# Reordering the first stages of a decoder layer on eight cores around each core's own tokens

## The chip, the cores and the metric

The kernel runs on all 8 NeuronCores of one Trainium2 chip. The cores do not talk to each other: each computes 32 of the 256 tokens of each of the 4 sequences. The metric is device microseconds of the slowest core. "Tensor engine" is PE in the profile, PEld its weight loads, "VectorE" DVE, "ScalarE" ACT, "GpSimd" POOL, and SP the engine that issues the loads.

## The reference, cut to what matters

One decoder layer with three parts, all in float32: a Mamba-2 style mixer, a mixture of experts chosen by token number, and a linear attention with a router. The change touches the mixer alone:

```python
def _ssm(x, W_in, conv_w, dt_bias, A_log, D, norm_w, W_out):     # x is the layer norm of the input
    zxbcdt = x @ W_in.T
    z, xBC, dt_raw = ...                                          # 512, 768 and 64 columns
    xBC = _causal_conv_silu(xBC, conv_w)                          # 4 taps back in time, then silu
    xs, Bh, Ch = ...                                              # 64 heads of 8; 128 and 128 columns
    dt = jax.nn.softplus(dt_raw + dt_bias)
    cum = jnp.cumsum(dt * -jnp.exp(A_log), axis=2)
    ...                                                           # y[i] = sum over j <= i of C[i].B[j]
    y = (Yd + Yoff) + D[None, None, :, None] * xs                 #   exp(cum[i] - cum[j]) dt[j] xs[j]
    yz = y * (z * jax.nn.sigmoid(z))
    yn = yz * jax.lax.rsqrt(jnp.mean(yz * yz, axis=-1, keepdims=True) + EPS) * norm_w
    return yn @ W_out.T
```

## The kernel before, in words

Each core loads, for each of the 4 batches, the 256 tokens that end with its own 32 (`x_all[:, b]`, two tiles of 128 tokens x 256 channels), zero where there is no past. It computes the mixer's output for the 128 own tokens (4 batches x 32) from the 224 past tokens of each batch and from the own ones. The program is written out by hand for each engine, and the order of the statements in an engine's block is the order in which the engine runs them; a semaphore wait stops that engine's queue alone. Every float32 matmul of the program is two rows (two passes) in the trace.

Front stage, per batch `b`: layer norm statistics on VectorE (`token_stats`), 1/sigma on ScalarE (`deviation`), normalising (`normalised` on VectorE; for batch 1 ScalarE does it with `shift`), four transposes on the tensor engine (`transpose_h`), and a copy to SBUF as `hT` on ScalarE (`turned`, which counts up `hT_sb`). As soon as `hT` of batches 0 and 1 is there, two of the ten channel units (B and the first 128 of xs) are projected for one batch at a time (`first_channels`) and convolved: the last tap by ScalarE out of PSUM (`first_tap_of_first`), taps 1 to 3 by VectorE (`tap_of_first`).

Second stage: step sizes (`step_sizes`, then softplus as abs, relu, exp and ln, an add and a product on GpSimd, which give `dt_heads` and `dta_heads`), all six channel groups of the own tokens (`own_channels`, `own_first_tap`, 18 instructions of `own_tap`, silu), the decay scan over the past (`dta_from`), its exponent times dt (`w_heads`), turned by `past_weights` and copied as `w_past`; the exponents of the own tokens (`exponents`, `ex_slot`, `ex_own`); the gate `z`; and the remaining past units 2 to 9 (`past_channels(n)`, `first_tap(n)`, `unit_tap(n, tap)`, `unit_silu(n)`), each of which needs one of three PSUM banks. `past_by_token(n)` turns a unit, and `weigh_past` multiplies it with `w_past`.

Third stage: the own tokens' values `xs_own`, the product `cb_own` of B and C, GpSimd's masks `cbm` and sources `src`, three `level` sums of matmuls, scaled by VectorE with `level_scale`, and the sum over the past (`seam`), scaled with `seam_scale`. GpSimd adds the own part up as `y_own`, and VectorE's `add_own` joins both. What follows, from the gated norm to the end of the layer, is a chain of short steps over all engines.

`keep_warm(n)` issues n matmuls on a tile of ones whose result nobody reads. `WARM_START` of them stand at the start, `WARM_FRONT` behind the landings of the first two inputs, `WARM_LOAD` between the front stage's matmuls.

## Time and profile before

| | |
|---|---|
| median of 3 runs | 86.25 us (86.19 to 86.93) |
| the profiled execution | 86.45 us |
| its spans, 8 cores | 84.0 to 84.6 us; the profile is of core 2, 84.6 us |
| granted clock, mean | 0.991 to 1.000 |
| busy | PE 90%, PEld 67%, DVE 61%, ACT 50%, POOL 36% |
| DMA | 7.06 MB, all loads issued at the start by SP |

The profile is one execution, read on its slowest core. The 1.85 us between the span and the profiled execution's time lie outside the first and last instruction. The tensor engine's 90% holds 14.6 us of `keep_warm` (92 rows), which hold nothing up where the engine would have waited anyway; so the share of busy time does not say where it is the bound, and the chain of waits has to be read instead.

### The profile page before, as it was taken

What the parts mean: (1) busy time and instruction counts of PE and PEld (TensorE: products, weight loads), DVE (VectorE), ACT (ScalarE), POOL (GpSimd) and SP (SyncE); (2) the same over time, 40 slices, a digit from 0 to 9 for tenths busy, and PEclk for the clock granted to TensorE, in tenths of its full rate; (3) what the DMA queues carried; (4) which work ended last, traced back from release to release, by engine and by line L of the source; (5) the groups of instructions that cost most, each with busy time, mean ns of one, the idle gap of its engine ahead of it and who ended that gap; (6) DMA issues with size and microseconds to landing.
All of it is one profiled execution on the core that took longest, in us unless ns stands there. A gap on an engine that the chain in (4) does not pass through costs nothing.

```text
span 84.6 us, 1480 instructions; the slowest of 8 cores (84.0 to 84.6 us)
## 1 busy us (share of the span) xinstructions
...
## 2 busy tenths in 40 slices
...
DMA packets 4423, 7.06 MB, mean 83 GB/s; under 512 B 704, under 2 KB 2752, under 8 KB 4288
## 3 DMA queue, kind: packets, MB, share of 16 engines
q1 hardware_dynamic: 4416, 6.97, 32.0%
...
## 4 chain that ended last, share of the span: by engine, by line
PE 52%; ACT 17%; DVE 14%; DMA 7%; issue 4%; SPq 3%; DVEq 0%; ACTq 0%
PE PS L478 7%; DMA x_all<-in_x_past 7%; DVE xc_own L1014 5%; PE PS L387 5%; PE PS L362 4%; PE PS L569 4%; PE PS L575 4%; PE PS L494 4%; SPq L276 3%; PE PS L627 2%; PE PS L334 2%; PE PS L549 2%; PE PS L503 2%; PE PS L414 2%; ACT xc L650 2%
## 5 line engine op out<-in xcount | busy, mean ns | idle before, releaser
L1023 DVE SCALAR_TENSOR_TENSOR xc<-PS,vecs_sb,xc 128x446 f32<-128x446 f32 (+2 forms) x24 | 15.1, 671 | 2.2 <-ACT xc L650 2.1
L362 PE MATMUL PS<-ones 128*128 128x128 f32 x92 | 14.6, 313 | 1.1 <-DVE ones L973 1.1
L362 PEld LDWEIGHTS PS<-ones 128*128 128x128 f32 x92 | 13.8, 226 | 1.4 <-DVE ones L973 1.1
L387 PE MATMUL PS<-hT,w_x 128*128 128x448 f32 x32 | 13.6, 548 | 0.0
L387 PEld LDWEIGHTS PS<-hT,w_x 128*128 128x128 f32 x32 | 5.5, 190 | 3.6 <-issue 3.5
L716 ACT ACTIVATE xc<-xc 128x448 f32<-128x448 f32 x10 | 5.6, 585 | 4.4 <-DVE xc L1023 4.4
L1014 DVE SCALAR_TENSOR_TENSOR xc_own<-PS,vecs_sb,xc_own 128x128 f32<-128x128 f32 x18 | 4.7, 344 | 3.6 <-ACT xc_own L695 3.6
L875 POOL COPY hT_own<-hT 128x64 f32<-128x64 f32 x4 | 0.9, 236 | 15.4 <-ACT hT L662 15.4
L928 POOL TENSOR_TENSOR src<-xsd,ex_slot 128x512 f32<-128x512 f32 x6 | 6.2, 1070 | 0.0
L979 DVE BATCH_NORM_STATS2 st<-x_all 128x6 f32<-128x256 f32 x8 | 3.0, 417 | 5.2 <-DMA x_all<-in_x_past 5.2
L494 PEld LDWEIGHTS PS<-ident_sb,xc 128*128 128x128 f32 (+1 forms) x32 | 3.5, 135 | 3.3 <-DVE past_src L1077 1.3
L478 PE MATMUL PS<-src,cbm 128*128 128x512 f32 x12 | 5.5, 592 | 0.0
L1077 DVE TENSOR_TENSOR past_src<-PS,w_past 128x512 f32<-128x512 f32 x8 | 5.4, 681 | 0.1
L494 PE MATMUL PS<-ident_sb,xc 128*128 128x128 f32 (+1 forms) x32 | 5.0, 279 | 0.3
L650 ACT ACTIVATE xc<-PS,vecs_sb 128x448 f32<-128x448 f32 x8 | 5.0, 628 | 0.0
L1039 DVE SCALAR_TENSOR_TENSOR xc<-PS,vecs_sb,xc 128x223 f32<-128x223 f32 (+2 forms) x12 | 4.6, 442 | 0.1
L662 ACT ACTIVATE hT<-PS 128x512 f32<-128x512 f32 x4 | 2.4, 600 | 4.5 <-PE PS L324 4.5
L414 PE MATMUL PS<-hT,w_x 128*128 128x224 f32 x16 | 3.6, 366 | 0.7 <-ACT hT L662 0.7
L569 PE MATMUL PS<-hm,experts_w 128*128 128x128 f32 x32 | 3.9, 276 | 0.0
L569 PEld LDWEIGHTS PS<-hm,experts_w 128*128 128x128 f32 x32 | 3.7, 192 | 0.0
L575 PE MATMUL PS<-experts_w,pm 128*128 128x256 f32 x16 | 3.7, 383 | 0.0
L414 PEld LDWEIGHTS PS<-hT,w_x 128*128 128x128 f32 x16 | 2.9, 189 | 1.1 <-ACT hT L662 1.1
...
## 6 DMA issues: line engine op xcount, KB each, us to landing
...
```

The source lines that it names most:

```text
L362: pe.matmul(PS[:, bank, 0:P], ones[:, :], ones[:, :], start=True, stop=True)
L387: mm = pe.matmul(unit_psum(n), w_x[:, m, kd, :], hT[:, kd, 2 * pair:2 * pair + 2, 0:PAST], start=(kd == 0), stop=(kd == KD - 1))
L414: mm = pe.matmul(first_psum(n, b), w_x[:, m, kd, :], hT[:, kd, b, 0:PAST], start=(kd == 0), stop=(kd == KD - 1))
L478: mm = pe.matmul(PS[:, LEVEL_BANKS[lv], :], cbm[:, s, :], src[:, s, :] if s < NS else xsd[:, :], start=(s == mine[0]), stop=(s == mine[-1]))
L494: mm = pe.transpose(tok_psum(n, c)[:, i * P:(i + 1) * P], xc[:, m, 2 * pair + i, c * P:c * P + ROWS[c]], ident[:, :])
L569: mm = pe.matmul(PS[:, UP_BANKS[m], 0:P], experts_w[:, e, kd, m * P:(m + 1) * P], hm[:, e, kd, :], start=(e == 0 and kd == 0), stop=(e == ...
L575: mm = pe.matmul(PS[:, Y2_BANK, 0:D], pm[:, e, m, :], experts_w[:, e, m, :], start=False, stop=(m == KD - 1 and e == E - 1))
L650: act.activation(xc[:, m, 2 * pair:2 * pair + 2, :], unit_psum(n), ACT.Identity, scale=conv_w[:, m, HALO:TAPS]).then_inc(past_taps[0], 1)
L716: act.activation(mine, mine, ACT.Silu).then_inc(xc_ready, 1)
L928: pool.tensor_tensor(heads(src[:, s, :]), heads(xsd[:, :]), over_head(ex_slot[:, s, :]), ALU.mult)\
L1014: dve.scalar_tensor_tensor(by_batch(xc_own[:, m, :]), own_psum(m)[:, :, HALO - tap:HALO - tap + OWN], conv_w[:, m, HALO - tap:TAPS - tap], ...
L1023: dve.scalar_tensor_tensor(mine[:, :, tap:], unit_psum(n)[:, :, 0:PAST - tap], conv_w[:, m, HALO - tap:TAPS - tap], mine[:, :, tap:], ALU. ...
```

## The change

In words: no warm matmuls behind the loads any more, and fewer between the front stage's matmuls; batch 1 is normalised by VectorE right behind its statistics, and the first taps move up between the statistics; the relu of the step sizes moves from ScalarE to VectorE; VectorE runs the decay scan between the two groups of own taps; ScalarE takes the own tokens' silus, values and product ahead of `first_tap(4)`, `w_past`, unit 1 and z; the tensor engine turns the own values and computes `cb_own` ahead of `past_weights` and unit 5; GpSimd starts with `xsd` and makes `seam_scale` last of the three scales, so that the waits on `scale_ready` count differently.

```diff
@@ -50,7 +50,7 @@
 FIRST = 2
-WARM_FRONT, WARM_LOAD = (6, 0), (3, 4, 3)
+WARM_LOAD = (2, 2, 2)
 WARM_START, WARM_GATE, WARM_NORM, WARM_TURN, WARM_SCALE, WARM_ROUTE, WARM_HEADS = 10, (2, 1), 2, 2, 9, 2, (2, 2)
@@ -313,10 +313,7 @@
         def _(pe):
             def transpose_h(b):
-                if b == 1:
-                    pe.wait_ge(h_ready_act, 1)
-                else:
-                    pe.wait_ge(h_ready, max(b, 1))
+                pe.wait_ge(h_ready, b + 1)
                 if b >= 2:
                     pe.wait_ge(hT_sb, b - 1)
                 for c in range(C):
@@ -362,9 +359,6 @@
                     pe.matmul(PS[:, bank, 0:P], ones[:, :], ones[:, :], start=True, stop=True)
             keep_warm(WARM_START, FIRST_WARM_BANK)
-            for b, n in enumerate(WARM_FRONT):
-                pe.wait_ge(in_x[b], 16)
-                keep_warm(n, FIRST_WARM_BANK)
             def own_channels(group):
@@ -447,8 +441,6 @@
             for kd in range(KD):
                 mm = pe.matmul(PS[:, 5, :], hT_own[:, kd, :], w_z[:, kd, :], start=(kd == 0), stop=(kd == KD - 1))
             mm.then_inc(z_ps, 1)
-            past_weights()
-            past_channels(5)
             def past_products(pair):
@@ -512,6 +504,8 @@
             mm.then_inc(xs_own_ps, 1)
             pe.wait_ge(ex_sb, 2)
             pe.matmul(PS[:, 3, H:H + P], xc_own[:, MB, :], xc_own[:, MC, :], start=True, stop=True).then_inc(cb_own_ps, 1)
+            past_weights()
+            past_channels(5)
             past_by_token(1)
             past_channels(6)
             past_by_token(2)
```

ScalarE's block:

```diff
@@ -674,19 +668,14 @@
             deviation(1)
             act.wait_ge(in_vecs, 16)
             first_tap_of_first(0, 0)
-            act.wait_ge(shift_ready, 1)
-            for c in range(C):
-                ins = act.activation(x_all[:, 1, c, :], x_all[:, 1, c, :], ACT.Identity, scale=rs[:, 1, c:c + 1],
-                                     bias=shift[:, c:c + 1])
-            ins.then_inc(h_ready_act, 1)
+            turned(1)
+            first_tap_of_first(1, 0)
             deviation(2)
-            first_tap_of_first(1, 0)
-            turned(1)
             deviation(3)
-            turned(2)
             act.wait_ge(first_ps, 2 * FIRST)
             first_tap_of_first(0, 1)
             first_tap_of_first(1, 1)
+            turned(2)
             turned(3)
             def own_first_tap(group):
@@ -700,8 +689,6 @@
             act.wait_ge(dt_ps, 1)
             act.activation(u_log[:, :, :], PS[:, DT_BANK, :].rearrange("p (b t) -> p b t", b=2), ACT.Abs, bias=dt_bias)\
                .then_inc(sp_act, 1)
-            act.activation(dt_heads[:, :, :], PS[:, DT_BANK, :].rearrange("p (b t) -> p b t", b=2), ACT.Relu, bias=dt_bias)\
-               .then_inc(u_ready, 1)
             act.wait_ge(sp_act, 2)
             act.activation(u_log[:, :, :], u_log[:, :, :], ACT.Exp, scale=-1.0).then_inc(sp_act, 1)
             act.wait_ge(sp_act, 3)
@@ -715,10 +702,10 @@
                 mine = xc[:, m, 2 * pair:2 * pair + 2, :]
                 act.activation(mine, mine, ACT.Silu).then_inc(xc_ready, 1)
+            first_tap(2)
             act.wait_ge(dt_own_ps, 1)
             act.activation(dt_own[:, :, :], PS[:, 3, 0:2 * H].rearrange("p (s h) -> p s h", s=2), ACT.Copy)\
                .then_inc(dt_own_sb, 1)
-            first_tap(2)
             act.wait_ge(pool_const, 5)
             act.wait_ge(scanned, 2)
             act.activation(w_heads[:, :, 0:PAST], dta_from[:, :, 1:], ACT.Exp).then_inc(w_exp, 1)
@@ -731,14 +718,11 @@
             act.activation(ex_own[:, :, :], PS[:, 3, half:half + (NL + 1) * H].rearrange("p (i h) -> p i h", h=H),
                            ACT.Exp).then_inc(ex_sb, 1)
             act.preload_act_table_set("silu_and_others")
-            act.wait_ge(w_past_ps, 1)
-            act.activation(w_past[:, :, :, :, :].rearrange("p a c b h -> p (c b) a h"),
-                           PS[:, 0, :].rearrange("p (i a h) -> p i a h", a=2, h=H), ACT.Copy).then_inc(w_past_ready, 1)
-            first_tap(4)
             for group in range(2):
                 act.wait_ge(own_taps, 3 * HALO * (group + 1))
                 mine = xc_own[:, 3 * group:3 * group + 3, :]
                 act.activation(mine, mine, ACT.Silu).then_inc(xc_own_ready, 1)
+            first_tap(4)
             def copy_past_products(pair):
                 act.wait_ge(cb_past_ps, pair + 1)
@@ -748,14 +732,17 @@
                        .then_inc(cb_past_sb, 1)
             unit_silu(0)
+            act.wait_ge(xs_own_ps, 1)
+            act.activation(xs_own[:, :], PS[:, 4, :], ACT.Copy).then_inc(xs_own_sb, 1)
+            act.wait_ge(cb_own_ps, 1)
+            act.activation(cb_own[:, :], PS[:, 3, H:H + P], ACT.Copy).then_inc(cb_own_sb, 1)
+            act.wait_ge(w_past_ps, 1)
+            act.activation(w_past[:, :, :, :, :].rearrange("p a c b h -> p (c b) a h"),
+                           PS[:, 0, :].rearrange("p (i a h) -> p i a h", a=2, h=H), ACT.Copy).then_inc(w_past_ready, 1)
             unit_silu(1)
             act.wait_ge(z_ps, 1)
             act.activation(z[:, :], PS[:, 5, :], ACT.Silu).then_inc(z_sb, 1)
             first_tap(5)
-            act.wait_ge(xs_own_ps, 1)
-            act.activation(xs_own[:, :], PS[:, 4, :], ACT.Copy).then_inc(xs_own_sb, 1)
-            act.wait_ge(cb_own_ps, 1)
-            act.activation(cb_own[:, :], PS[:, 3, H:H + P], ACT.Copy).then_inc(cb_own_sb, 1)
             unit_silu(2)
             unit_silu(3)
             first_tap(6)
```

GpSimd's and VectorE's:

```diff
@@ -909,9 +896,7 @@
                 pool.tensor_tensor(heads(scale), heads(z[:, :]), over_head(ex_own[:, lv, :]), ALU.mult).then_inc(scale_ready, 1)
-            pool.wait_ge(z_sb, 1)
-            pool.wait_ge(ex_sb, 2)
-            gate(seam_scale[:, :], SEAM)
+            pool.wait_ge(dt_own_sb, 1)
             pool.wait_ge(xs_own_sb, 1)
             pool.tensor_tensor(heads(xsd[:, :]), heads(xs_own[:, :]), over_head(dt_own[:, 0, :]), ALU.mult)\
                 .then_inc(xsd_ready, 1)
@@ -932,8 +917,11 @@
             pool.wait_ge(coef_ready, 1)
             pool.tensor_tensor(heads(own_term[:, :]), heads(xs_own[:, :]), over_head(coef[:, :]), ALU.mult)\
                 .then_inc(own_sum, 1)
+            pool.wait_ge(z_sb, 1)
+            pool.wait_ge(ex_sb, 2)
             gate(level_scale[:, 0, :], 0)
             gate(level_scale[:, 1, :], 1)
+            gate(seam_scale[:, :], SEAM)
             pool.wait_ge(norm_mean_ready, 1)
             pool.wait_ge(w_sum_ready, MZ)
             pool.tensor_tensor(w_mean[:, :], w_sum[:, :], norm_mean[:, :], ALU.mult).then_inc(w_mean_ready, 1)
@@ -988,20 +976,37 @@
                                             ALU.subtract, ALU.mult)
                 ins.then_inc(h_ready, 1)
-            def shifted(b):
-
-                dve.wait_ge(rstd_ready, b + 1)
-                dve.scalar_tensor_tensor(shift[:, :], mv[:, b, :, 0], -1.0, rs[:, b, :], ALU.mult, ALU.mult)\
-                   .then_inc(shift_ready, 1)
+            def tap_of_first(n, b, tap):
+
+                m, _ = UNITS[n]
+                mine = xc[:, m, b, tap:]
+                before, after = (past_taps if b else first_taps)[tap - 1:tap + 1]
+                dve.wait_ge(before, n + 1)
+                dve.scalar_tensor_tensor(mine, first_psum(n, b)[:, 0:PAST - tap], conv_w[:, m, HALO - tap:TAPS - tap], mine,
+                                         ALU.mult, ALU.add).then_inc(after, 1)
             token_stats(0)
             normalised(0)
             token_stats(1)
+            normalised(1)
+            dve.wait_ge(in_vecs, 16)
+            tap_of_first(0, 0, 1)
+            tap_of_first(0, 0, 2)
             token_stats(2)
-            shifted(1)
             token_stats(3)
+            tap_of_first(1, 0, 1)
             normalised(2)
             normalised(3)
+            tap_of_first(0, 0, 3)
+            tap_of_first(1, 0, 2)
+            tap_of_first(1, 0, 3)
+            dve.wait_ge(past_taps[0], FIRST)
+            for tap in range(1, TAPS):
+                for n in range(FIRST):
+                    tap_of_first(n, 1, tap)
+            dve.wait_ge(sp_act, 2)
+            dve.tensor_scalar(dt_heads[:, :, :], PS[:, DT_BANK, :].rearrange("p (b t) -> p b t", b=2), dt_bias, 0.0,
+                              ALU.add, ALU.max).then_inc(u_ready, 1)
             def own_tap(group, tap):
```

In VectorE's second stage (the deleted lines of `tap_of_first` are those that the piece above has further up):

```diff
-            own_tap(0, 1)
-            own_tap(0, 2)
-            own_tap(0, 3)
...
+                own_tap(0, tap)
             dve.wait_ge(pool_const, 4)
             dve.wait_ge(dta_ready, 1)
             for i in range(2):
                 dve.tensor_tensor_scan(dta_from[:, i, 0:PAST][:, ::-1], one_col[:, :].broadcast_to([P, PAST]),
                                        dta_heads[:, i, 0:PAST][:, ::-1], 0.0, ALU.mult, ALU.add).then_inc(scanned, 1)
+            for tap in range(1, TAPS):
+                own_tap(1, tap)
             def gated_level(lv):
-                dve.wait_ge(scale_ready, lv + 2)
+                dve.wait_ge(scale_ready, lv + 1)
...
+            dve.wait_ge(scale_ready, NL)
             dve.wait_ge(seam_ps, 1)
```

What stands on VectorE from the normalising of batch 0 on (`st` and `mv` are the statistics, `x_all` the normalised tokens, `xc` the convolved past channels). Before:

```order
L987 TENSOR_SCALAR x_all<-x_all,mv,rs 128x256 [waits rstd_ready]
L987 TENSOR_SCALAR x_all<-x_all,mv,rs 128x256
L979 BN_STATS st<-x_all 128x6 [waits in_x1]
L979 BN_STATS st<-x_all 128x6
L982 BN_AGGR mv<-st 128x2 [waits stats] x2
L979 BN_STATS st<-x_all 128x6 [waits in_x2]
L979 BN_STATS st<-x_all 128x6
L982 BN_AGGR mv<-st 128x2 [waits stats] x2
L994 SCALAR_TENSOR_TENSOR shift<-mv,rs 128x2 [waits rstd_ready]
L979 BN_STATS st<-x_all 128x6 [waits in_x3]
L979 BN_STATS st<-x_all 128x6
L982 BN_AGGR mv<-st 128x2 [waits stats] x2
```

And now:

```order
L975 TENSOR_SCALAR x_all<-x_all,mv,rs 128x256 [waits rstd_ready]
L975 TENSOR_SCALAR x_all<-x_all,mv,rs 128x256
L967 BN_STATS st<-x_all 128x6 [waits in_x1]
L967 BN_STATS st<-x_all 128x6
L970 BN_AGGR mv<-st 128x2 [waits stats] x2
L975 TENSOR_SCALAR x_all<-x_all,mv,rs 128x256 [waits rstd_ready]
L975 TENSOR_SCALAR x_all<-x_all,mv,rs 128x256
L985 SCALAR_TENSOR_TENSOR xc<-PS,vecs_sb,xc 128x223 [waits first_tap0,in_vecs]
L985 SCALAR_TENSOR_TENSOR xc<-PS,vecs_sb,xc 128x222 [waits first_tap1]
L967 BN_STATS st<-x_all 128x6 [waits in_x2]
L967 BN_STATS st<-x_all 128x6
L970 BN_AGGR mv<-st 128x2 [waits stats] x2
```

Batch 1 is normalised right behind its own statistics, without `shift`, and two taps that wait for ScalarE's first tap stand ahead of the statistics of batch 2.

On the tensor engine, from the product for the gate z (`w_z`) on; `w_heads` is what `past_weights` turns, the rows with `hT,w_x` are unit 5 (and, behind `past_by_token(1)`, unit 6), `ident_sb,xc` is `past_by_token`. Before:

```order
L448 MATMUL PS<-w_z,hT_own 128x512 [waits own_taps,hT_own_ready,in_z]
L448 MATMUL PS<-w_z,hT_own 128x512
L353 MATMUL PS<-ident_sb,w_heads 128x128 [waits w_heads_ready]
L353 MATMUL PS<-ident_sb,w_heads 128x128 x3
L387 MATMUL PS<-hT,w_x 128x448 [waits past_tap3]
L387 MATMUL PS<-hT,w_x 128x448
L511 MATMUL PS<-ident_sb,xc_own 128x128 [waits xc_own_ready]
L511 MATMUL PS<-ident_sb,xc_own 128x128 x3
L514 MATMUL PS<-xc_own 128x128 [waits ex_sb]
L494 MATMUL PS<-ident_sb,xc 128x128 [waits xc_ready,w_past_ready]
L494 MATMUL PS<-ident_sb,xc 128x128
L494 MATMUL PS<-ident_sb,xc 96x128 x2
```

And now:

```order
L442 MATMUL PS<-w_z,hT_own 128x512 [waits own_taps,hT_own_ready,in_z]
L442 MATMUL PS<-w_z,hT_own 128x512
L503 MATMUL PS<-ident_sb,xc_own 128x128 [waits xc_own_ready]
L503 MATMUL PS<-ident_sb,xc_own 128x128 x3
L506 MATMUL PS<-xc_own 128x128 [waits ex_sb]
L350 MATMUL PS<-ident_sb,w_heads 128x128 [waits w_heads_ready]
L350 MATMUL PS<-ident_sb,w_heads 128x128 x3
L381 MATMUL PS<-hT,w_x 128x448 [waits past_tap3]
L381 MATMUL PS<-hT,w_x 128x448
L486 MATMUL PS<-ident_sb,xc 128x128 [waits xc_ready,w_past_ready]
L486 MATMUL PS<-ident_sb,xc 128x128
L486 MATMUL PS<-ident_sb,xc 96x128 x2
```

The four transposes of the own values and `cb_own` now come ahead of `past_weights` and unit 5, not behind them.

On ScalarE, from the exponents of the own tokens to `first_tap(5)`, which is the last row here that writes `xc` from `PS`. Before, down to the copy of `cb_own` (that of `first_tap(5)` is the third last row):

```order
L728 ACTIVATE ex_slot<-PS 128x384 [waits ex_ps]
L731 ACTIVATE ex_own<-PS 128x256 [waits ex_ps]
L733 ACT_TABLE_LOAD
L735 ACTIVATE w_past<-PS 128x4x2x64 [waits w_past_ps]
L650 ACTIVATE xc<-PS,vecs_sb 128x448 [waits past_ps]
L741 ACTIVATE xc_own<-xc_own 128x384 [waits own_taps] x2
L716 ACTIVATE xc<-xc 128x448 [waits past_tap3] x2
L753 ACTIVATE z<-PS 128x512 [waits z_ps]
L650 ACTIVATE xc<-PS,vecs_sb 128x448 [waits past_ps]
L756 ACTIVATE xs_own<-PS 128x512 [waits xs_own_ps]
L758 ACTIVATE cb_own<-PS 128x128 [waits cb_own_ps]
```

And now:

```order
L715 ACTIVATE ex_slot<-PS 128x384 [waits ex_ps]
L718 ACTIVATE ex_own<-PS 128x256 [waits ex_ps]
L720 ACT_TABLE_LOAD
L724 ACTIVATE xc_own<-xc_own 128x384 [waits own_taps] x2
L644 ACTIVATE xc<-PS,vecs_sb 128x448 [waits past_ps]
L703 ACTIVATE xc<-xc 128x448 [waits past_tap3]
L736 ACTIVATE xs_own<-PS 128x512 [waits xs_own_ps]
L738 ACTIVATE cb_own<-PS 128x128 [waits cb_own_ps]
L740 ACTIVATE w_past<-PS 128x4x2x64 [waits w_past_ps]
L703 ACTIVATE xc<-xc 128x448 [waits past_tap3]
L744 ACTIVATE z<-PS 128x512 [waits z_ps]
L644 ACTIVATE xc<-PS,vecs_sb 128x448 [waits past_ps]
```

The own silus (`xc_own`) follow the table load directly, `xs_own` and `cb_own` are copied ahead of `w_past`, and `first_tap(5)` stands behind all of them.

## Rows read from the trace of the kernel before

**Rows 1.** Chain that ended last in order of time, front stage: start, us, what

```profile
2.59 0.43 SPq L276
...
3.54 5.97 DMA x_all<-in_x_past
...
9.54 0.75 DVE st L979 x2
...
10.58 1.09 ACT x_all L679 x2
```

**Rows 2.** Timeline of all engines, front stage: start, us, engine, line

```profile
5.11 0.73 DVE L987 TENSOR_SCALAR x_all<-x_all,mv,rs 128x256 f32<-128x256 f32 x2 [0.67 <-ACT rs L658]
...
7.05 0.60 PE L324 MATMUL PS<-ident_sb,x_all 128*128 128x128 f32 x4
...
8.34 1.78 PE L414 MATMUL PS<-hT,w_x 128*128 128x224 f32 x8
...
16.48 0.61 ACT L662 ACTIVATE hT<-PS 128x512 f32<-128x512 f32 x1
```

**Rows 3.** The page's groups: out<-in xcount | busy, mean ns | idle before

```profile
L1039 DVE SCALAR_TENSOR_TENSOR xc<-PS,vecs_sb,xc 128x223 f32<-128x223 f32 (+2 forms) x12 | 4.6, 442 | 0.1
```

**Rows 4.** DMA issues: KB each, us from issue to landing

```profile
w_x<-in_w_b SPq DMA_DIRECT2D x1, 128.0 KB, 4.7
```

**Rows 5.** Core 0, warm matmuls in 5 to 6 us: busy (rows touched)

```profile
5.00:6.00 1.00, 1.00 (x12) 1.00 (x11) 1.00 0.70 180
```

**Rows 6.** Core 6, the same slice

```profile
5.00:6.00 1.00, 1.00 (x7) 1.00 (x6) 1.00 0.55 105
```

**Rows 7.** Timeline of the tensor engine, second stage

```profile
17.23 1.94 PE L334 MATMUL PS<-hT,w_dt 128*64 128x512 f32 x8 [0.83 <-ACT hT L662]
...
23.84 0.15 PEld L344 LDWEIGHTS PS<-ident_sb,dt_heads 64*32 64x32 f32 x8 [0.84 <-POOL dta_heads L883]
...
28.76 1.45 PE L448 MATMUL PS<-w_z,hT_own 128*128 128x512 f32 x3
...
30.48 0.60 PE L353 MATMUL PS<-ident_sb,w_heads 128*128 128x128 f32 x4
...
30.91 1.67 PE L387 MATMUL PS<-hT,w_x 128*128 128x448 f32 x4
...
33.41 0.66 PE L511 MATMUL PS<-ident_sb,xc_own 128*128 128x128 f32 x4 [0.83 <-ACT xc_own L741]
...
33.90 0.39 PE L514 MATMUL PS<-xc_own 128*128 128x128 f32 x2
```

**Rows 8.** Timeline of ScalarE, second stage

```profile
19.79 0.68 ACT L703 ACTIVATE dt_heads<-PS,vecs_sb 128x512 f32<-128x512 f32 x1
...
30.12 1.28 ACT L733 ACT_TABLE_LOAD   x1
...
34.66 0.64 ACT L650 ACTIVATE xc<-PS,vecs_sb 128x448 f32<-128x448 f32 x1
```

**Rows 9.** Timeline of VectorE, second stage

```profile
22.45 4.75 DVE L1014 SCALAR_TENSOR_TENSOR xc_own<-PS,vecs_sb,xc_own 128x128 f32<-128x128 f32 x18 [3.59 <-ACT xc_own L695]
...
27.11 1.13 DVE L1061 TENSOR_TENSOR_SCAN dta_from<-one_col,dta_heads 128x224 f32<-128x224 f32 x2
...
35.33 1.27 DVE L1023 SCALAR_TENSOR_TENSOR xc<-PS,vecs_sb,xc 128x446 f32<-128x446 f32 x2 [0.91 <-ACT xc L650]
```

**Rows 10.** Chain in order of time, third stage

```profile
37.25 0.66 PE PS L494 x4
...
52.58 1.87 PE PS L503 x32
```

**Rows 11.** Timeline of GpSimd and the add behind it

```profile
34.86 1.08 POOL L910 TENSOR_TENSOR seam_scale<-z,ex_own 128x512 f32<-128x512 f32 x1 [1.38 <-ACT z L753]
...
51.88 2.63 POOL L950 TENSOR_TENSOR y_own<-y_own,terms 128x512 f32<-128x512 f32 x2
...
54.61 0.42 DVE L1122 TENSOR_TENSOR yz<-yz_seam,y_own 128x256 f32<-128x256 f32 x1
```

27 lines of the change are left out of this document (4 added, 23 removed).

## The prediction

> **What bounds the kernel now.** The busy shares do not say it, so I read the chain of waits in order of time first, and then the timeline of each engine around the places where the chain changes engines. The chain has four stretches. In the first, the chain goes through the loads: the third batch's tokens are issued at 3.54 us and land 5.97 later, at 9.51. Only behind their statistics (9.54) does VectorE make `shift` for batch 1, whose tokens had long been there, and ScalarE normalises batch 1 from 10.58 on [rows 1]. The front stage ends when the fourth `hT` is copied, at 16.48 + 0.61 = 17.09 [rows 2]; I call this moment H. The second stretch goes from H over step sizes, own taps, the scan, ScalarE's queue with its table load, and `first_tap(5)`, to the first `weigh_past`; `past_by_token(3)`, which needs it, starts at 37.25 on the tensor engine [rows 10]. I call that R. It is 20.16 behind H. The third stretch, from R to the seam's 32 matmul rows that end at 54.45, is the tensor engine without a hole of any size [rows 10]. The fourth, the 30 us behind it, is untouched by the change and comes along as a block. So a gain is what H and then R come forward by, provided that nothing else, GpSimd above all, ends later than the tensor engine in the third stretch.
>
> **The front stage, up to H.** Two things change. First, VectorE normalises batch 1 right behind its own statistics, so that only batches 2 and 3 depend on late loads. Second, the transposes of batch 0 no longer stand behind six warm matmuls that wait for batch 1's landing. Batch 0 is normalised at 5.11 + 0.73 = 5.84, yet its transposes start at 7.05 [rows 2]. Ten warm matmuls are 20 rows; on core 6 seven of them touch the slice from 5 to 6 us [rows 6], so one starts every 0.21 us or so, and 20 of them, from a little behind 1 us on, end near 5.3. Transposes can then start at 5.87 and the copy is done by 7.1. The weights of unit 0 (`w_b`) are issued at 2.59 [rows 1] and take 4.7 us [rows 4], so they land at 7.3: `first_channels` starts there and not at 8.34 [rows 2].
>
> Two paths then lead to H, and the later one counts. *By the weights:* `first_channels` of batch 0 issue 1.5 us of rows (1.78 with the last one's end [rows 2]), two warm matmuls add 0.43, transposes to copy take 0.64 and the copy 0.6, `first_channels` of batch 1 again 1.5 and 0.2 for their end, ScalarE's two first taps 0.8, now ahead of `turned(2)`, and then two copies of 0.6: 7.3 + 7.0 = 14.3. *By the third batch's tokens:* landing 9.51, up to 0.2 of waiting for the two taps that now stand ahead (0.44 each [rows 3], and they begin as soon as ScalarE has the first tap, at about 8.9), two batches of statistics at 0.95 each (0.75 [rows 1] and the aggregates), one tap 0.44, two normalisings 0.73 each [rows 2], transposes 0.64, copy 0.6: 14.8. Before, H came 7.6 behind that landing; now it comes 5.3 behind it. The gain at H is thus 2.3 at most, if the tensor engine's clock rises when it did. Granted clock is shown as 1.00 throughout, yet the rows of ones start at half the rate at first: twelve touch the slice from 5 to 6 us on core 0 [rows 5], seven on core 6 [rows 6]. So the rate doubles, as from 1.2 to 2.4 GHz, before that slice on one core and behind it on another. I looked at all eight: the step lies between 4.5 and 7 us, and on five of them behind 5.3, where the ones now end. From there to 7.3 the engine has half a microsecond of nothing and four transposes. If the step comes late, 1.5 us of `first_channels`, the transposes and the ones run at half rate and add up to 1.5 on the path by the weights, which overtakes the other: a gain at H of 0.9. The slowest of eight cores sets the time, so I take 1.5, the middle of 0.9 and 2.3.
>
> The Trainium skill (TensorE: Matmul & The Clock Gate, Part 1) says that the array starts at the lower rate, that sustained activity releases it, and that the number of slow matmuls differs from run to run; by that rule removing warm matmuls speaks against this change. The trace agrees as far as it shows different moments on different cores; by the rule taken strictly the gain at H would be the lower end, by the traced rate of core 0 the upper.
>
> **From H to R.** The tensor engine's own queue first, since with earlier inputs it runs almost through. The matmuls of `step_sizes` start 0.14 behind H, at 17.23, those of z at 28.76; between them it waits only for `dta_heads`, 0.3 us up to 23.84 once the rows ahead had drained [rows 7]. Without that wait z starts at H + 11.4. z issues for 1.72 (to 30.48), the own transposes and `cb_own` for about 0.7 (33.41, 33.90 and their ends), `past_weights` for 0.43, unit 5 takes 1.67 to its end [rows 7]: unit 5 is complete at H + 15.9.
>
> Would anything hold that up? `dta_heads`: ScalarE's relu (0.68, of which 0.46 is its turn in the queue between abs and exp [rows 8]) is gone, so it comes 0.46 earlier, at H + 6.3, just ahead of its need at 6.5. The relu on VectorE is not in the trace in this form; the nearest rows are ScalarE's own 0.68 [rows 8] and VectorE's taps of 446 columns out of PSUM (two in 1.27 [rows 9]); 0.7 it is, and it lies beside ScalarE's exp and ln (1.2 together), so it costs nothing unless VectorE is late by over half a microsecond. From below it cannot pay more than the 0.46. VectorE: 18 own taps take 4.75 and the scans 1.13 [rows 9]; they start at H + 5.0, so group 0 is done at 7.4, the scans at 8.5 and group 1 at 10.9, in time for z at 11.4 by half a microsecond. In return the scans end at H + 8.5 and not at 28.24, 11.1 behind H, so that ScalarE's exponents and GpSimd's `w_heads` are long done when `past_weights` wants them. ScalarE: the own exponents are ready at H + 10.3, the table load (1.28 [rows 8]) ends at 11.6, the two own silus at 12.5, ahead of the own transposes at 13.1.
>
> Then ScalarE is what counts. Its queue is now `xs_own`, `cb_own`, `w_past`, silu of unit 1, z, `first_tap(5)`. `xs_own` can start at H + 13.75. The steps start about 0.5 apart, `cb_own` 0.16, and `w_past` waits for `past_weights` until 14.45; so `first_tap(5)` starts at H + 15.95, together with unit 5's end, and takes 0.65 ([rows 8] has it at 0.64): H + 16.6. From the start of VectorE's tap behind it to R it was 37.25 - 35.33 = 1.92 [rows 9, 10], and that work is the same: R = H + 18.5 against H + 20.16. That is 1.6; I take 1.5, because every hand-over that the trace does not show costs some hundredths.
>
> **Behind R.** GpSimd was as critical as the tensor engine: from 34.86 its queue ran without a pause to 54.51, and `add_own`, which needs `y_own`, stands at 54.61 [rows 11]. Had its start not moved, all of the gain would be lost. It moves more than R does: `xsd`, first now, can start when `xs_own` is copied, H + 14.3, where `seam_scale` (1.08) started at H + 17.8. The same 19.65 us of work then has 3.5 us more against H, less what it waits for (`coef` and `w_sum`, which move with R, and the last `term`). The last of the two additions (half of 2.63) started at 53.2; its term was there about 0.25 sooner, so on the old clock it can end at 54.25, 0.3 ahead of its need.
>
> **Sum.** 1.5 at H and 1.5 behind it: the profiled execution goes from 86.45 (span 84.6 and 1.85 around it) to 83.45. The three runs before have a median of 86.25, 0.2 under the profiled one, so on the medians I forecast 83.3.
>
> **Rivals.**
> *A, the forecast,* both gains, with the clock's step between its two ends: 86.25 - 1.5 - (0.9 to 2.3) gives 82.5 to 83.9. Chance 0.6.
> *B, only the front's gain arrives.* VectorE is queued strictly, and z waits for own taps that now stand behind the scans; if the relu, the taps of batch 1 or `dta_heads` come 1 us late, z, the own transposes, and ScalarE's queue behind them all come late. The margins are 0.2 to 0.6 us, so a part of it is easily lost, all 1.5 hardly: 84.0 to 84.8. Chance 0.22.
> *C, the gain stops at GpSimd or at the third stretch.* A wait for `scale_ready`, `coef` or `w_sum` that I have placed wrongly keeps `y_own` near its old 54.5. Against it stands the 3.5 us earlier start. 85.4 to 86.8. Chance 0.1.
> *D, the change does not reach H:* loads land later than here, and both paths hang on them. That would move H in both kernels; 84.8 by the second gain alone. Chance 0.04.
> *E, slower, by the clock.* If the engine sees the step only behind H, both rounds of `first_channels` (3 us), transposes and ones go at half rate, H comes at about 18.1, 1.0 later than before, and `step_sizes` costs 1.9 more: +2.9 - 1.5, about 87.6. It decides from about 3 us of work at half rate on the path, that is, a step later than some 13 us. In the old kernel slices with the tensor engine half idle did not bring the low rate back, and the latest step of eight was at 7. Chance 0.04.
>
> **How the numbers follow.** A is the likeliest, so 83.3. The range reaches from A's lower bound to the upper end of B and D: 82.5 to 85.0, which leaves out C and E and some of the edges, about 0.18. A measurement here can tell about 1% from no change, 0.86 us: faster means under 85.4. A, B and D lie there, 0.86; C mostly within 1%, 0.09; E and the rest of C, 0.05.
>
> **What would show it.** Transposes of batch 0 at 5.9, `first_channels` at 7.3 (or at half rate), the fourth `hT` at 14.8 to 16.2; VectorE's first wait behind the own taps only for `first_tap(5)`, near H + 16.6; `past_by_token(3)` at H + 18.5; no hole on the tensor engine from there to the seam; `y_own` ready just ahead of `add_own`. The prediction is wrong if z waits for own taps, if `first_tap(5)` comes behind H + 17.5, or if the rows of ones between the channels start 0.2 apart on the slowest core.

## The result, and the profile after

| | before | after |
|---|---|---|
| median, 4 runs of each on the same chip | 86.37 us (86.19 to 86.93) | 83.17 us (83.05 to 84.52) |
| ratio after to before | | 0.9614 (95%: 0.9557 to 0.9672) |
| profiled execution | 86.45 us | 83.05 us |
| its slowest core and span | core 2, 84.6 us | core 5, 81.3 us |
| H (fourth `hT` copied), slowest core; all cores | 17.09; 16.32 to 17.09 | 15.45; 14.73 to 15.45 |
| R (`past_by_token(3)` starts), same cores | 37.25 | 34.04 |
| R to the end of the span | 47.35 | 47.26 |

The change takes 3.9% off. Ratios, here and below, leave out executions in which a die shows a lower granted clock and those over 1.5% above the fastest of their kernel (here the one of 84.52), medians take all, and where only one execution is left no ratio is given. Of the 3.3 us of span, 1.64 are gone at H, 1.57 between H and R, and 0.09 behind R. Forecast were 1.5, 1.5 and nothing.

The chain of waits of the kernel after, front stage and what follows (start, us, what; answers to [rows 1, 2]):

```profile
2.58 5.44 DMA w_x<-in_w_b
...
8.16 1.01 PE PS L408 x4
...
9.25 0.46 ACT xc L662
...
9.82 0.46 DVE xc L985
...
10.30 0.45 DVE xc L985
10.75 0.66 DVE st L967 x2
...
13.51 1.31 PE PS L321 x8
...
14.85 0.61 ACT hT L656
...
15.59 1.94 PE PS L331 x8
```

The third batch's tokens are gone from the chain. It now begins with the weights of unit 0, goes through `first_channels` (L408), ScalarE's first tap (L662), VectorE's two taps (L985) and only then through the statistics (L967). The timeline of the same core, front stage (start, us, engine, line, the idle time ahead and what ended it), shows that the load is not what the statistics wait for:

```profile
6.26 0.63 PE L321 MATMUL PS<-ident_sb,x_all 128*128 128x128 f32 x4 [1.29 <-DVE x_all L975]
...
8.16 1.75 PE L408 MATMUL PS<-hT,w_x 128*128 128x224 f32 x8 [0.82 <-DMA w_x<-in_w_b]
...
9.82 0.93 DVE L985 SCALAR_TENSOR_TENSOR xc<-PS,vecs_sb,xc 128x223 f32<-128x223 f32 x2 [1.05 <-ACT xc L662]
...
10.67 0.74 DVE L967 BATCH_NORM_STATS2 st<-x_all 128x6 f32<-128x256 f32 x2
...
14.21 1.24 ACT L656 ACTIVATE hT<-PS 128x512 f32<-128x512 f32 x2
```

Transposes of batch 0 start at 6.26 (7.05 before), `first_channels` at 8.16 behind a wait of 0.82 for the weights, and the statistics of the third batch at 10.67, directly behind the two taps and without a wait for the load.

The tensor engine, second stage (answers to [rows 7]):

```profile
22.02 0.15 PEld L341 LDWEIGHTS PS<-ident_sb,dt_heads 64*32 64x32 f32 x8 [0.65 <-POOL dta_heads L870]
...
26.94 1.88 PE L442 MATMUL PS<-w_z,hT_own 128*128 128x512 f32 x4
...
28.65 0.60 PE L503 MATMUL PS<-ident_sb,xc_own 128*128 128x128 f32 x4
...
29.75 1.67 PE L381 MATMUL PS<-hT,w_x 128*128 128x448 f32 x4
```

VectorE's relu, and then the scan, the second group of own taps and ScalarE's rows in that stage (answer to [rows 8, 9]):

```profile
18.29 0.75 DVE L1008 TENSOR_SCALAR dt_heads<-PS,vecs_sb 128x512 f32<-128x512 f32 x1 [0.86 <-ACT u_log L690]
```

From 20 us on:

```profile
22.72 1.13 DVE L1043 TENSOR_TENSOR_SCAN dta_from<-one_col,dta_heads 128x224 f32<-128x224 f32 x2
...
23.77 2.39 DVE L1019 SCALAR_TENSOR_TENSOR xc_own<-PS,vecs_sb,xc_own 128x128 f32<-128x128 f32 x9
...
25.87 1.28 ACT L720 ACT_TABLE_LOAD   x1
...
27.16 0.94 ACT L724 ACTIVATE xc_own<-xc_own 128x384 f32<-128x384 f32 x2
...
29.29 0.60 ACT L736 ACTIVATE xs_own<-PS 128x512 f32<-128x512 f32 x1 [0.20 <-PE PS L503]
...
31.46 0.63 ACT L644 ACTIVATE xc<-PS,vecs_sb 128x448 f32<-128x448 f32 x1
```

Against H = 15.45 the z matmuls (L442) start at 11.5, the table load ends at 11.7, `xs_own` starts at 13.8 and `first_tap(5)` at 16.0; forecast were 11.4, 11.6, 13.75 and 15.95. The tensor engine runs from the step sizes to `cb_own` without a pause, as forecast.

The third stage in the chain (answers to [rows 10]):

```profile
33.39 0.61 DVE past_src L1061
...
34.04 0.66 PE PS L486 x4
...
42.51 0.69 DVE past_src L1061
43.20 1.77 DVE xc L1028 x3
...
45.00 0.59 ACT xc L703
...
45.72 0.63 PE PS L486 x4
```

GpSimd and the add behind it in the timeline (answers to [rows 11]):

```profile
30.04 1.08 POOL L901 TENSOR_TENSOR xsd<-xs_own,dt_own 128x512 f32<-128x512 f32 x1 [0.95 <-ACT xs_own L736]
...
33.55 6.29 POOL L913 TENSOR_TENSOR src<-xsd,ex_slot 128x512 f32<-128x512 f32 x6
...
49.87 1.27 POOL L938 TENSOR_TENSOR y_own<-y_own,terms 128x512 f32<-128x512 f32 x1 [0.99 <-DVE terms L1052]
...
51.47 0.41 DVE L1106 TENSOR_TENSOR yz<-yz_seam,y_own 128x256 f32<-128x256 f32 x1
```

`y_own` is complete at 51.14, 0.33 ahead of the add, and GpSimd stands idle for 0.99 ahead of its last addition, which it did not before. The stage from R on goes once through VectorE and ScalarE now, but the way from R to the end is as long as before.

### The profile page after: what moved, and what is told of

Read it like the earlier page. It is cut to its first block, busy times and chain, and to the rows that moved or that the text cites. A ratio compares the mean times of both kernels' runs of the same rounds, so it can differ in the third digit from the quotient of the medians.

```text
span 81.3 us, 1441 instructions; the slowest of 8 cores (80.5 to 81.3 us)
## 1 busy us (share of the span) xinstructions
PE 72.6 (89%) x512; PEld 53.6 (66%) x512; DVE 52.1 (64%) x136; ACT 41.7 (51%) x111; POOL 30.8 (38%) x52
## 4 chain that ended last, share of the span: by engine, by line
PE 63%; DVE 15%; DMA 7%; ACT 6%; issue 4%; SPq 2%; DVEq 0%; ACTq 0%
PE PS L381 12%; DMA w_x<-in_w_b 7%; PE PS L563 4%; PE PS L569 4%; PE PS L470 4%; PE PS L359 4%; PE PS L367 4%; PE PS L486 3%; DVE xc L1028 3%; PE PS L621 2%; PE PS L331 2%; PE PS L543 2%; PE PS L442 2%; SPq L276 2%; PE PS L495 2%
## 5 line engine op out<-in xcount | busy, mean ns | idle before, releaser
L359 PE MATMUL PS<-ones 128*128 128x128 f32 x72 | 11.5, 306 | 1.1 <-DVE ones L961 1.1
L359 PEld LDWEIGHTS PS<-ones 128*128 128x128 f32 x72 | 10.6, 219 | 1.4 <-DVE ones L961 1.1
L862 POOL COPY hT_own<-hT 128x64 f32<-128x64 f32 x4 | 0.9, 236 | 13.8 <-ACT hT L656 13.8
L985 DVE SCALAR_TENSOR_TENSOR xc<-PS,vecs_sb,xc 128x223 f32<-128x223 f32 (+2 forms) x12 | 4.7, 438 | 1.1 <-ACT xc L662 1.0
L967 DVE BATCH_NORM_STATS2 st<-x_all 128x6 f32<-128x256 f32 x8 | 3.0, 412 | 3.1 <-DMA x_all<-in_x_past 3.1
L408 PE MATMUL PS<-hT,w_x 128*128 128x224 f32 x16 | 3.5, 364 | 1.5 <-DMA w_x<-in_w_b 0.8
L408 PEld LDWEIGHTS PS<-hT,w_x 128*128 128x128 f32 x16 | 2.9, 189 | 1.9 <-ACT hT L656 1.9
L321 PE MATMUL PS<-ident_sb,x_all 128*128 128x128 f32 x16 | 2.5, 282 | 1.5 <-DVE x_all L975 1.5
## 6 DMA issues: line engine op xcount, KB each, us to landing
experts_w<-in_ctxT SPq DMA_DIRECT2D x1, 1024.0 KB, 13.8
w_out_sb<-in_w_out SPq DMA_DIRECT2D x1, 512.0 KB, 11.7
w_v<-in_w_v SPq DMA_DIRECT2D x1, 256.0 KB, 11.4
```

The costliest lines, as they stand in the source:

```text
L359: pe.matmul(PS[:, bank, 0:P], ones[:, :], ones[:, :], start=True, stop=True)
L408: mm = pe.matmul(first_psum(n, b), w_x[:, m, kd, :], hT[:, kd, b, 0:PAST], start=(kd == 0), stop=(kd == KD - 1))
```

## The experiments

For every core of every profile I took the start and length of the first `first_channels`, H, and the way from H to the end of the first `weigh_past` (0.04 ahead of R). That way is 20.09 to 20.26 before and 18.54 to 18.55 after on all eight cores, so 0.1 us is readable there where medians tell half a microsecond. H itself depends on when the loads land, which differs from one execution to the next: the slowest core of `second_only` has it 0.36 earlier than that of the kernel before with the same front stage, and `front_only` 0.34 earlier than the kernel after. In several executions one or two cores ran `first_channels` wholly or partly at half rate (below); the medians of those kernels contain them, so the per-core numbers decide.

**Each half alone.** `front_only` is the kernel after with every engine's order behind H as before; `second_only` is the kernel before with only the part behind H changed. The core of the first, against the kernel after, on VectorE and the tensor engine:

```diff
-            past_weights()
-            past_channels(5)
             past_by_token(1)
...
+            for tap in range(1, TAPS):
+                own_tap(1, tap)
             dve.wait_ge(pool_const, 4)
```

> The changed front stage up to the fourth hT copy (H), with everything behind it in the order of the kernel before, relu, scan, own silus, seam scale and all. Theory (two gains that add): H near 15.4 as in the changed kernel, the release of past_by_token(3) again about 20.2 behind H, so 1.6 of the 3.2 us, 84.7 us. Rival (one gain only, GpSimd's earlier start in the second stage being what the end hangs on): the front's gain would not arrive, 86.0 or more.

> The mirror image: front stage and warm matmuls as in the kernel before, all orders behind it as changed. Theory: H near 17.0, the release of past_by_token(3) 18.6 behind it, 84.7 us. Rival (the second stage's order only pays once inputs come early, since z waits for own taps that stand behind the scans): no more than 0.5 of gain, 85.9.

| | median | ratio to before | H, cores | H to end of weighing |
|---|---|---|---|---|
| `front_only` | 84.50 | 0.9812 (0.9730 to 0.9893) | 14.68 to 15.11 | 20.09 to 20.13 |
| `second_only` | 84.43 | 0.9830 (0.9732 to 0.9927) | 15.83 to 16.73 | 18.54 |

Both came close to the expected 84.7. The product of the ratios is 0.9645, and together they measure 0.9614. The traces say it more sharply: between these two profiles H of the slowest core differs by 1.62 (16.73 and 15.11) and the way behind it by 1.57, as between before and after. The gains add, and neither needs the other. Rival B, only the front's gain, would have been `front_only`'s 84.5.

**What the second half consists of.** Three runs undo one move each.

```diff
 scan_back, VectorE: the scan behind both groups of own taps again
+            for tap in range(1, TAPS):
+                own_tap(1, tap)
             dve.wait_ge(pool_const, 4)
...
-            for tap in range(1, TAPS):
-                own_tap(1, tap)
 relu_back: the relu on ScalarE again
+            act.activation(dt_heads[:, :, :], PS[:, DT_BANK, :]..., ACT.Relu, bias=dt_bias).then_inc(u_ready, 1)
...
-            dve.tensor_scalar(dt_heads[:, :, :], ..., dt_bias, 0.0, ALU.add, ALU.max).then_inc(u_ready, 1)
 seam_first, GpSimd: seam_scale ahead of xsd again
+            gate(seam_scale[:, :], SEAM)
             pool.wait_ge(xs_own_sb, 1)
...
             gate(level_scale[:, 1, :], 1)
-            gate(seam_scale[:, :], SEAM)
```

> The changed kernel with the decay scans behind all own taps again, as before. Theory (the scans feed w_heads, which past_weights needs only near H + 13.8; late scans end at H + 10.9 and ScalarE's exponent of them stands ahead of first_tap(3), the own exponents, the table load and the own silus): these all move 2.4 later, xs_own and first_tap(5) follow, the release at about H + 20.0, 84.6 us, that is nearly all of the second stage's 1.57. Rival (ScalarE's later queue has room for it): under 0.5, 83.6. Rival (own taps done earlier let z start earlier): faster than 83.2.

> The changed kernel with the relu of the step sizes back on ScalarE, between abs and exp. The prediction gave the move nothing beyond its 0.46 us, for dta_heads only. Theory: dta_heads comes 0.46 later, the tensor engine's own_step_sizes wait for it, and ScalarE's exponents and first_tap(5) move along, the release of past_by_token(3) 18.9 to 19.0 behind H instead of 18.54, 83.6 us. Rival (hidden behind past_channels(2)): no difference, 83.2.

> The changed kernel with seam_scale first on GpSimd again, waiting for z. z is there at H + 16.1 where xs_own is at H + 14.4, and the product takes 1.08, so GpSimd's whole row starts about 2.8 later against H. Theory (GpSimd was as critical as the tensor engine): y_own ends 0.3 + ... later than add_own needs it: its slack in the changed kernel is 0.33 at the end and about 0.9 of waits ahead of it, so some 1.5 us are lost, 84.7 us. Rival (the loss is smaller, since the rest of the row waits for terms anyway): under 0.5, 83.6.

| | median | ratio to before | H to end of weighing | `y_own` ahead of the add |
|---|---|---|---|---|
| `scan_back` | 85.95 | 0.9903 (0.9865 to 0.9940) | 20.31 to 20.34 | 0.32 |
| `relu_back` | 84.47 | 0.9703 (0.9633 to 0.9774) | 18.72 to 18.74 | 0.32 |
| `seam_first` | 84.05 | 0.9724 (0.9671 to 0.9778) | 18.54 | 0.20 to 0.26 |

The scan's place is worth 1.79 us, more than the whole half (1.57): with the new order of ScalarE and the tensor engine but the scan late, the kernel is 0.2 worse there than in the old order. So the rest of the half is worth nothing without the scan's move; what that move is worth without the rest no run shows. The chain of `scan_back`, on its slowest core (H = 16.71), shows how it reaches R:

```profile
25.80 0.60 DVE xc_own L1019 x2
26.40 1.06 DVE dta_from L1045 x2
...
27.54 0.58 ACT w_heads L711
28.11 0.53 ACT xc L644
28.64 0.38 ACT ex_slot L715
29.02 0.27 ACT ex_own L718
...
29.31 1.28 ACT L720
30.60 0.94 ACT xc_own L724 x2
...
32.53 0.49 ACT xs_own L736
```

The scan ends 10.8 behind H. The exponent of `w_heads` waits for it at the head of ScalarE's queue, and own exponents, table load, own silus and own values stand behind it. In the kernel after, the scan ends 8.4 behind H, and ScalarE reaches `xs_own` early enough to wait 0.20 for the tensor engine there. The expectation had the direction, but put R at H + 20.0; it came at 20.4. The relu is worth 0.19, where 0.4 was expected: `dta_heads` is ready 6.27 behind H in the kernel after and 6.71 in `relu_back`, but the tensor engine takes it up at 6.57 and 6.77, and z starts at 11.49 and 11.68. The place of `seam_scale` is worth nothing. GpSimd and the add in `seam_first`, core 0 (H = 14.70):

```profile
30.84 1.08 POOL L897 TENSOR_TENSOR seam_scale<-z,ex_own 128x512 f32<-128x512 f32 x1 [2.50 <-ACT z L744]
31.87 1.08 POOL L903 TENSOR_TENSOR xsd<-xs_own,dt_own 128x512 f32<-128x512 f32 x1
...
47.88 2.64 POOL L937 TENSOR_TENSOR y_own<-y_own,terms 128x512 f32<-128x512 f32 x2
...
50.72 0.41 DVE L1105 TENSOR_TENSOR yz<-yz_seam,y_own 128x256 f32<-128x256 f32 x1
```

`xsd` starts 17.2 behind H in place of 14.6, but `seam_scale`'s 1.08 no longer stand further down, so the rest of the queue is 1.5 later. The kernel after has waits of 0.99, 0.37 and 0.16 in that queue, 1.5 together; they take it up, and `y_own` comes only 0.1 closer to the add. And `seam_scale` itself starts 16.1 behind H, where it started 17.8 behind it before: z comes 1.6 earlier on ScalarE, by as much as R. The medians of these kernels are some 1 us above what these ways explain; each has cores at half rate in its profile (`relu_back` one, the others two), which the next part is about.

**The clock.** `old_warm` puts the old warm matmuls back, `no_start` takes those at the start away.

```diff
 old_warm
-WARM_LOAD = (2, 2, 2)
+WARM_FRONT, WARM_LOAD = (6, 0), (3, 4, 3)
 no_start
-WARM_START, ... = 10, ...
+WARM_START, ... = 0, ...
```

> The changed kernel with the warm matmuls of before put back (six behind the first landing, a wait for the second landing, and 3, 4, 3 in between). Theory: the part of the front's gain that the warm matmuls hide is small, since the changed kernel waits for w_b anyway until about 8.0; first_channels start 0.3 to 0.8 later and the two more matmuls ahead of the second transposes cost 0.43, H comes 0.6 to 1.0 later, 83.9 us. Rival (the warm matmuls were the front's loss): all 1.6 go, 84.8. Rival (they bring the clock up earlier and pay for themselves): 83.2 or less.

> The changed kernel without its ten warm matmuls at the start; those between the front stage's matmuls stay. It asks what the cold clock costs, which the trace of the changed kernel never showed beyond the first transposes. Rival E of the prediction (low rate through first_channels): rows of first_channels start 0.37 apart and not 0.19, both rounds or one, H 1 to 2.5 later, 84.2 to 85.7 us. Theory (the path by VectorE's taps and statistics hides part): 0.5 to 1.5 later, 84.1. Other way (the clock rises on the loads' time anyway): 83.2.

`old_warm`: 84.05 us, close to the expected 83.9, ratio 0.9738 (0.9668 to 0.9808); H at 15.01 to 15.95. On the slowest core fewer warm matmuls are thus worth about 0.5 at H, and the other moves in front about 1.1; but H differs by some 0.35 between two executions of one front stage, and the medians of these two kernels by 0.9, so the split is rough. (On two of its cores the way from H to the weighing was 18.84 and 18.92: there the 80 rows that make the exponents take 1.61 and 1.70 in place of 1.32; the traces do not show why.) `no_start`: 84.55 us, ratio 0.9802 (0.9738 to 0.9866). The timeline of its core 0:

```profile
7.73 3.35 PE L408 MATMUL PS<-hT,w_x 128*128 128x224 f32 x8
...
12.91 1.78 PE L408 MATMUL PS<-hT,w_x 128*128 128x224 f32 x8 [0.69 <-ACT hT L656]
```

Eight rows that take 1.78 at the full rate take 2.36 to 3.35 on all eight cores, and the second round 1.78 on all of them: the rate steps from 1.2 to 2.4 GHz within or just behind the first round. H comes at 15.64 to 17.22, the slowest core 1.8 later than in the kernel after. That is more than the 0.5 to 1.5 expected, and what its rival, a small form of E, had named: one round at the low rate, H 1 to 2.5 later. With ten warm matmuls at the start the step mostly lies ahead of `first_channels`, but not always. In the nine profiles with them and without those behind the loads, 10 of 72 cores ran the first round at 2.47 to 3.13, none of them in the profile after. Their H comes 0.9 to 1.6 behind that of the latest core at full rate. In 24 cores with the old warm matmuls there was none. The tensor engine of such a core, here core 3 of `relu_back`:

```profile
1.05 4.64 PE L359 MATMUL PS<-ones 128*128 128x128 f32 x20 [1.05 <-DVE ones L963]
6.91 1.08 PE L321 MATMUL PS<-ident_sb,x_all 128*128 128x128 f32 x4 [1.22 <-DVE x_all L977]
...
8.68 2.69 PE L408 MATMUL PS<-hT,w_x 128*128 128x224 f32 x8
```

The 20 rows of ones take 4.64, all at the low rate, then the engine stands idle for 1.22, and the four transposes take 1.08 in place of 0.63. Nine of the ten look like this. All ten are among the 17 cores of those 72 whose transposes start at 6.39 or later, where batch 0's tokens came late. On 11 of these 17 the ones ran wholly at the low rate (4.63 or 4.64), and nine of the 11 are the late ones; on the other two the step fell into the idle time, for their transposes take 0.63. The tenth, core 1 of `scan_back`, had the rate and lost it:

```profile
1.06 4.35 PE L359 MATMUL PS<-ones 128*128 128x128 f32 x20 [1.06 <-DVE ones L961]
6.80 0.63 PE L321 MATMUL PS<-ident_sb,x_all 128*128 128x128 f32 x4 [1.40 <-DVE x_all L975]
...
8.11 3.13 PE L408 MATMUL PS<-hT,w_x 128*128 128x224 f32 x8 [0.24 <-ACT hT L656]
```

Here the granted clock shows it too. It is 1.00 up to 8.2 us, 0.69 from 8 to 9, 0.50 from 9 to 11 and 1.00 again from 11.8 on; on the page of that core it is the 5 and the 7 in the row of 40 slices (9 stands for 90% and more):

```profile
PEclk9999579999999999999999999999999999999997
```

The mean of that core is 0.975. Four untraced executions of kernels with the same start have one core at 0.974 to 0.979 each (two of `scan_back`, one of `relu_back`, one of `seam_first`), each time the slowest of its execution; by their clock they seem to be of this second kind. On the other nine cores, and in `no_start`, every slice shows 1.00 while the rows run at half rate: there the rate has not changed yet, and only the durations tell.

One execution of the result, 84.52, has one core with a span of 82.7 where the others have 80.8 to 81.3, and a clock of 0.997; it fits the first kind, but that execution has no trace.

**The front's own path, and a version that beats both.** `taps_late` puts VectorE's early taps behind the normalising of batches 2 and 3, as before; `taps_late_w0` also drops the two warm matmuls between the channels of batch 0 and the transposes of batch 1; `loads` issues `w_b` ahead of batch 1's tokens; `loads_taps_w0` is all of these, and `start_14` is that with 14 warm matmuls at the start.

```diff
 taps_late
-            tap_of_first(0, 0, 1)
-            tap_of_first(0, 0, 2)
             token_stats(2)
             token_stats(3)
-            tap_of_first(1, 0, 1)
             normalised(2)
             normalised(3)
+            tap_of_first(0, 0, 1)
+            tap_of_first(0, 0, 2)
+            tap_of_first(1, 0, 1)
 taps_late_w0
-WARM_LOAD = (2, 2, 2)
+WARM_LOAD = (2, 0, 2)
 loads
             load(ident[:, :], t["ident"], in_ident)
+            load(flat(w_x[:, MB, :, :], "p k n"), t["w_b"], in_wb)
             load(flat(x_all[:, 1, :, :], "p c d"), t["x_past"][1], in_x[1])
             load(vecs[:, :], t["vecs"], in_vecs)
-            load(flat(w_x[:, MB, :, :], "p k n"), t["w_b"], in_wb)
 start_14
-WARM_START, ... = 10, ...
+WARM_START, ... = 14, ...
```

> The changed kernel with VectorE's first taps moved behind the statistics and the normalising of batches 2 and 3. In its trace these statistics never wait for their load: two taps that hang on first_channels stand ahead, and the fourth hT copy (H) comes 7.3 behind the start of first_channels on every core. Theory (two nearly equal paths from there, one by the taps and statistics, one by the second first_channels, two first taps and two copies on ScalarE): H comes only 0.2 earlier, 83.0 us. Rival (the taps in front are what sets H): 0.6 to 1 earlier, 82.3 us. Other way (the taps done late hold up the relu or the own taps on VectorE): 83.5.

> The same, and the two warm matmuls between first_channels and the transposes of batch 1 (0.43 us on the other path) removed as well. Theory of two paths: both are shorter now, H 0.6 earlier than in the changed kernel, 82.6 us. Rival (the clock, for want of those matmuls, falls back or rises later): rows of the second first_channels apart by 0.37, 84 us.

> The changed kernel with the weights of unit 0 (w_b) loaded ahead of batch 1's tokens, not behind them and the vectors. On five of eight cores first_channels waited for w_b, up to 0.8 us. Theory (H hangs on the start of first_channels by a constant 7.3): first_channels start with the copy of batch 0 on all cores, at 7.4 to 7.6, the slowest core gains 0.5, 82.7 us. Rival (batch 1's tokens, later by a load of 128 KB, take over): no gain, 83.2.

> All three together. Theory: 0.6 and 0.5 add up while batch 2's tokens (landed near 9.3) and batch 1's do not become the bound: H near 14.5, 82.2 us. Rival (the loads take over, for both paths start from tokens that land later): 82.6 to 82.9.

> The kernel of loads_taps_w0 (weights of unit 0 loaded ahead of the third and fourth batch's tokens, VectorE's first taps behind the statistics, no warm matmuls between the channel units) with 14 warm matmuls at the start in place of 10. Those end at about 6.1 us, so they can hold the transposes of batch 0 up by at most 0.3 us against 5.7 to 6.5 there. If the cores whose first channels run at half rate (2.5 to 3.3 us in place of 1.78) are those that had too little work ahead of them, then four more matmuls remove the transposes of 0.74 to 1.09 us as well (to 0.63), first channels take 1.78 on all cores, H stays at 13.7 to 14.8 and the timed runs lie closer together: 82.0 to 83.2 us, median about 82.6. If the half rate comes from something that such matmuls don't touch, one or two cores still show 2.5 us or more and the median stays at 82.9 or above. If they only delay, H comes 0.1 to 0.3 later on every core: 83.1. In every case the way from H to the end of the first weighting is 18.54 us.

| | median (all runs of it) | ratio to before | H, cores at full rate | H behind the start of `first_channels` | cores at half rate |
|---|---|---|---|---|---|
| after | 83.17 (83.05 to 84.52) | 0.9614 (0.9557 to 0.9672) | 14.73 to 15.45 | 7.3 | 0 |
| `taps_late` | 83.86 (82.42 to 90.94) | none | 14.28 to 14.76 | 6.9 | 2 |
| `taps_late_w0` | 83.43 (83.08 to 90.48) | 0.9695 (0.9662 to 0.9728) | 13.89 to 14.28 | 6.5 | 2 |
| `loads` | 84.02 (82.88 to 91.44) | 0.9693 (0.9636 to 0.9751) | 14.63 to 15.14 | 7.3 | 1 |
| `loads_taps_w0` | 82.86 (81.94 to 83.49) | 0.9607 (0.9555 to 0.9658) | 13.65 to 14.66 | 6.5 or more | 0 |
| `start_14` | 82.61 (82.32 to 82.74) | 0.9577 (0.9554 to 0.9600) | 13.70 to 15.12 | 6.5 or more | 0 |

In the first four rows, on every core at full rate but one, the way from the start of `first_channels` to H is the same to 0.1: 7.3 with the taps ahead of the statistics, 6.9 without, 6.5 without the two warm matmuls too. (The one is a core of `loads` with 7.55, whose batch 1 landed at 7.26.) So the taps cost 0.4 at H, where 0.2 was expected, and the other path, through the second round of `first_channels`, is right behind. The medians of `taps_late`, `taps_late_w0` and `loads` missed what was expected of them (83.0, 82.6 and 82.7) by 0.8 to 1.3: H came forward on the cores at full rate, on the latest of them by 0.7, 1.2 and 0.3, and the cores at half rate took it back. The second round of `first_channels` takes 1.78 on every core of `taps_late_w0`, so the rate did not fall for want of the two matmuls. With `w_b` ahead of batch 1's tokens no core waits for the weights, but those tokens land later and become the end of another path: in the last two kernels H is 7.28 or 7.29 behind the start of the statistics of batch 1 on every core where these start at 6.78 or later. That is the rival of `loads_taps_w0`, the loads take over, and its 82.86 lies where the rival had it, though three of its six executions also have a core at 81.4 or more, for which there is no trace. The slowest core of `start_14`:

```profile
7.59 1.97 PE L408 MATMUL PS<-hT,w_x 128*128 128x224 f32 x8 [0.24 <-ACT hT L656]
7.83 0.75 DVE L967 BATCH_NORM_STATS2 st<-x_all 128x6 f32<-128x256 f32 x2 [1.74 <-DMA x_all<-in_x_past]
```

VectorE waits 1.74 for batch 1's tokens there, and H = 7.83 + 7.29 = 15.12, where 14.8 was expected at most. Even so `start_14` has the lowest median of all, 82.61, as expected: its five executions lie within 0.42 us (the six of `loads_taps_w0` within 1.55), no core of them has a span over 81.0, and in its profile the transposes take 0.60 to 0.63 on all cores, where 26 of the 72 cores with ten matmuls took over 0.7. Its gain over the kernel after is some 0.4% by the ratios, whose intervals overlap. That no core came late in one profile would alone prove little, for at 10 in 72 eight cores without one are common; the even transposes and the 40 spans of five executions make it likely, not certain, that the late starts are gone. The 14 warm matmuls end between 6.0 and 6.7 and so run up to the transposes on every core; against the landing of batch 0's tokens the transposes start 0 to 0.3 later for them.

## Why the prediction was right, and where it was not

**Bound and split: right.** The chain's four stretches, H and R as its two marks, and R to the end as a block were the right frame: 47.35 against 47.26. The gains at H (1.64 against 1.5) and behind it (1.57 against 1.6 worked out, 1.5 taken) add, as `front_only` and `second_only` show.

**The front stage: the size was right, the way to it missed.** I had two paths that I took for separate, with the taps ahead of the third batch's statistics costing up to 0.2. They cost about 1.3 on that path: in `taps_late` these statistics start at 8.46 to 9.39, in the kernel after at 9.95 to 10.67, always straight behind the taps. The taps come when `first_channels` and ScalarE allow, so the third batch's landing sets nothing and both paths hang on the start of `first_channels`. The term that failed is "by the third batch's tokens: 9.51 + 5.3"; in its place stands the start of `first_channels` plus 7.3. Nor did the weights land at 7.3 on the slowest core: they took 5.4 in place of 4.7 and the matmuls start at 8.16. The two errors of path and landing, 14.8 against 15.45, were covered by the allowance of 0.8 for the clock, which that profile did not need: the size at H is in part luck. The path by the weights was priced well: its terms add up to 6.9, stated as 7.0, and `taps_late` measures 6.9.

**The clock: the right mechanism at the wrong weight.** The lower end of the gain at H does not follow from its terms: 14.3 and 1.5 at half rate make 15.8, a gain of 1.3, not 0.9, and the middle would have been 1.8. On the nine late cores and the one that lost the rate, all in kernels with the new front stage or a shorter one, H is 15.64 to 16.83, against 17.09 before. I put the step at half way for the slowest core and a late one, "E", at 0.04. The ones, which I had end at 5.3, end at 5.69 on most cores, wholly at the low rate, so the step comes even later than I read. In the profile after only the transposes of three cores are slow (0.84 to 0.88 in place of 0.63). But 10 of 72 cores with the same start have a late step, or lose the rate again, which costs 0.9 to 1.6 at H, and with eight cores that is a good part of the executions. I had also argued that the low rate does not come back in half-idle slices; on core 1 of `scan_back` it did, with a granted clock of 0.50. It never reached E's 2.9, because the second round of `first_channels` is at full rate even in `no_start`. The Trainium skill (TensorE: Matmul & The Clock Gate, Part 1) says that the number of slow matmuls varies from run to run, so that the same kernel can be measured with few or many; the cores of one kernel here agree with that, from 1.78 to 3.13 us for the same eight rows.

**From H to R: right in its times, wrong in what carries them.** Every mark stands within 0.15 us of its forecast, from z to `first_tap(5)`. The relu took 0.75 where I took 0.7. But I named the scan's move "in return", as something that makes ScalarE's exponents early, and worked the gain out on ScalarE's later queue; without the scan's move all of the gain is gone (1.79), and the reordered silus and values are worth nothing alone. The relu, for which I allowed up to 0.46, gives 0.19 at R: `dta_heads` comes 0.44 earlier, but the tensor engine can use only 0.20 of it.

**GpSimd: its end right, its reason wrong.** The margin ahead of the add was 0.3 in the forecast and 0.33 in the trace. But I put the safety down to the new order, `xsd` first (which starts at H + 14.6, where I had 14.3), and the expectation of `seam_first` (84.7) followed from that; it missed, since with the old order the add is where it was. What brings GpSimd forward is z, on which it had waited and which ScalarE now finishes 1.6 earlier against H (16.05 behind it, 17.68 before); the order adds 1.5 us of slack that nobody uses. Rival C would have needed z to stay behind.
